# Logits of the next pair of tiles made chunk by chunk between the block groups of the attention product

## What was changed

In slots that have both a product and logits, each logits chunk follows the product of one block group on TensorE, and ScalarE's copies take turns: group k, then chunk k-1. The wait for the loaded queries moves ahead of the first transposes of the tile. In slots with logits alone the order stays as it was.

```diff
 def attend(a):
     pe.wait_ge(kept_ready, per_tile(step, g - 1, a) + 1)
+    if begin:
+        pe.wait_ge(q_loaded[a], 32 * (GROUPS * step + g + 2))
     for k in range(PASSES + 1):
...
         if k >= 1:
...
             last.then_inc(pt_used, 1)
+            if begin:
+                logits(a, k - 1)
-def logits(a):
-    pe.wait_ge(q_loaded[a], 32 * (GROUPS * step + g + 2))
-    for k, (c, n) in enumerate(CHUNKS):
-        i = (a * NC + k) % 2
-        wait(pe, lg_copied, NC * per_tile(step, g + 1, a) + k - 1)
...
+def logits(a, k):
+    c, n = CHUNKS[k]
+    i = (a * NC + k) % 2
+    wait(pe, lg_copied, NC * per_tile(step, g + 1, a) + k - 1)
+    pe.matmul(lg[i][:, 0:n], qh[a][:, :], kt[:, c:c + n], start=True, stop=False)
+    pe.matmul(lg[i][:, 0:n], ql[a][:, :], kt[:, c:c + n], start=False, stop=True).then_inc(lg_done, 1)
...
     if end:
         attend(a)
-    if begin:
-        logits(a)
+    elif begin:
+        pe.wait_ge(q_loaded[a], 32 * (GROUPS * step + g + 2))
+        for k in range(NC):
+            logits(a, k)
...
 # ScalarE
 for k in range(PASSES):
     copy_bank(base + a * PASSES + k, (a * PASSES + k) % 2, min(BLOCKS, NT - k * BLOCKS))
+    if begin and k >= 1:
+        copy_logits(a, k - 1)
...
 if begin:
-    for k, (c, n) in enumerate(CHUNKS):
...
+    for k in range(NC - 1 if end else 0, NC):
+        copy_logits(a, k)
```

More of the change, by code:

```diff
@@ L455, in attend @@
                                 last.then_inc(pt_used, 1)
-                    def logits(a):
-                        pe.wait_ge(q_loaded[a], 32 * (GROUPS * step + g + 2))
-                        for k, (c, n) in enumerate(CHUNKS):
-                            i = (a * NC + k) % 2
-                            wait(pe, lg_copied, NC * per_tile(step, g + 1, a) + k - 1)
-                            pe.matmul(lg[i][:, 0:n], qh[a][:, :], kt[:, c:c + n], start=True, stop=False)
-                            pe.matmul(lg[i][:, 0:n], ql[a][:, :], kt[:, c:c + n], start=False, stop=True).then_inc(lg_done, 1)
+                                if begin:
[6 more added lines that the diff above has]
+                        pe.matmul(lg[i][:, 0:n], ql[a][:, :], kt[:, c:c + n], start=False, stop=True).then_inc(lg_done, 1)
                     for a in range(TILES):
@@ L605, in slot, with copy_logits @@
                                 graph(a, half)
+                    def copy_logits(a, k):
+                        c, n = CHUNKS[k]
+                        m = min(n, N - c)
+                        act.wait_ge(lg_done, NC * per_tile(step, g + 1, a) + k + 1)
+                        act.activation(es[a][:, c:c + m], lg[(a * NC + k) % 2][:, 0:m], ACT.Copy).then_inc(lg_copied, 1)
                     for a in range(TILES):
```

## The program it belongs to

```python
for s in range(STEPS):
    logits = Xa @ W1 @ W2 @ (Xa @ W3).T
    A = softmax(keep_top_p(logits, 0.9))   # by sorting each row
    Xf = Rf @ Xf                           # adjacency over its row sums
    Xb = Rb @ Xb                           # adjacency over its column sums
    Xa = A @ Xa
    Z = Z + (Xf @ U1[s] + Xb @ U2[s] + Xa @ U3[s])
Y = X + Z                                  # then a layer norm, and the input is added
```

## Where the time went without the edit

| what | value |
|---|---|
| median of 3 runs | 2721.86 us (2718.79 to 2722.99) |
| profiled execution: its own time | 2721.55 us |
| its span | 2718.7 us |
| PE busy | 2147.6 us (79%) |
| DVE busy | 2045.1 us (75%) |
| ACT busy | 1254.9 us (46%) |
| chain that ended last | PE 48%, DVE 26%, ACT 9% |
| matmuls `lg` L463 and L464 | 364 each, 168.2 and 140.0 us busy |
| copies `e<-lg` L625 | 364, 190.1 us busy |
| copies `pt<-tr` L589 | 442, 239.2 us busy |
| load `ql<-q_lo`, issue to landing | 2.6 us median |

### Its profile

The page is one execution under the profiler, slowest core; times in us unless marked ns, Lnnn a source line. Parts: engine busy times, 40 slices in busy tenths (PEclk is TensorE's granted clock), DMA queues, the critical chain, the costliest instruction groups (busy, mean ns, idle before and its releaser), DMA issues.

```text
span 2718.7 us, 31649 instructions
## 1 busy us (share of the span) xinstructions
PE 2147.6 (79%) x8542; PEld 1466.4 (54%) x8542; DVE 2045.1 (75%) x5740; ACT 1254.9 (46%) x1684; POOL 118.6 (4%) x171
## 2 busy tenths in 40 slices
PE   2759985899898989236897999595999999998755
PEld 1537764677676767123345556263565566566344
DVE  2387788787887878851588788888887888788873
ACT  3435442555445555004345665362555655654331
POOL 1010000000000000000000000000000000000001
PEclk9979997999999999668998999797999999999877
DMA  5344443344444441002220211111112111211100
GB/s 127 115 106 99 102 92 88 86 104 97 98 104 116 116 115 50 10 2 95 85 79 1 70 38 46 46 36 45 35 41 64 40 48 52 70 31 39 38 16 20
DMA packets 94430, 180.97 MB, mean 67 GB/s; under 512 B 8832, under 2 KB 54336, under 8 KB 94272
## 3 DMA queue, kind: packets, MB, share of 16 engines
q1 hardware_dynamic: 86784, 135.07, 16.5%
q0 software_dynamic: 7488, 44.31, 8.4%
HBM read 158.89 MB, written 20.45 MB: 66 GB/s over the span
## 4 chain that ended last, share of the span: by engine, by line
PE 48%; DVE 26%; ACT 9%; issue 9%; DVEq 4%; DMA 2%; SPq 0%; POOL 0%; ACTq 0%; POOLq 0%
PE ax L453 20%; PE sg L526 11%; DVE e L1147 5%; PE tr L433 5%; DVE w L996 3%; ACT e L625 3%; DVE found L1000 3%; PE lg L463 3%; DVE w L852 2%; PE op L498 2%; ACT pt L589 2%; ACT e L652 2%; PE op L506 1%; PE lg L464 1%; DVEq L777 1%
## 5 line engine op out<-in xcount | busy, mean ns | idle before, releaser
L526 PE MATMUL sg<-feat,slab 128*128 128x257 f32 (+1 forms) x2704 | 896.4, 488 | 44.5 <-DMA slab<-in_adjt 44.5
L526 PEld LDWEIGHTS sg<-feat,slab 128*128 128x128 f32 x2704 | 507.6, 190 | 420.8 <-issue 320.6
L670 ACT ACTIVATE junk<-e,minus_t 128x3327 bf16<-128x3327 f32 x144 | 442.2, 3071 | 265.2 <-DVE minus_t L845 217.7
L589 ACT ACTIVATE pt<-tr 128x512 f32<-128x512 f32 (+1 forms) x442 | 239.2, 558 | 667.1 <-PE tr L433 664.5
L433 PE MATMUL tr<-ident,e 128*128 128x128 f32 x1352 | 210.8, 284 | 259.2 <-DVEq L1165 171.5
L453 PE MATMUL ax<-xa,pt 128*128 128x256 f32 x1352 | 335.6, 395 | 86.6 <-ACT pt L589 86.6
L433 PEld LDWEIGHTS tr<-ident,e 128*128 128x128 f32 x1352 | 174.8, 147 | 301.3 <-DVEq L1165 129.1
L453 PE MATMUL ax<-feat,pt 128*128 128x256 f32 x1352 | 329.4, 389 | 6.3 <-ACT pt L589 6.3
L453 PEld LDWEIGHTS ax<-xa,pt 128*128 128x128 f32 x1352 | 254.8, 198 | 123.4 <-ACT pt L589 53.7
L852 DVE SCALAR_TENSOR_TENSOR w<-e,tx 128x3327 f32<-128x3327 f32 x84 | 309.6, 3686 | 7.6 <-issue 0.5
L453 PEld LDWEIGHTS ax<-feat,pt 128*128 128x128 f32 x1352 | 249.9, 194 | 42.4 <-ACT pt L589 8.4
(11 more groups left out here) (249 smaller groups left out, 1811.3 us busy)
## 6 DMA issues: line engine op xcount, KB each, us to landing
slab<-in_adjt SPq DMA_DIRECT2D x104, 448.0 KB, 3.4
xa<-in_adjt POOLq DMA_DIRECT2D x52, 832.0 KB, 8.7
slab<-in_adjt SPq DMA_DIRECT2D x104, 384.0 KB, 3.2
part_dram<-part SPq DMA_DIRECT2D x26, 256.0 KB, 4.0
part<-part_dram SPq DMA_DIRECT2D x26, 256.0 KB, 3.9
xa<-in_x SPq DMA_DIRECT2D x1, 3328.0 KB, 15.7
qh<-q_hi SPq DMA_DIRECT2D x52, 64.0 KB, 2.4
ql<-q_lo SPq DMA_DIRECT2D x52, 64.0 KB, 2.6
```

What stands on the lines that cost most here:

```text
L526: last = pe.matmul(dst, slab[p % 2][:, b, :], rhs, start=j == 0, stop=step == 0 and j == NT - 1)
L589: act.activation(pt[i][:, 0:blocks * P], tr[i][:, 0:blocks * P], ACT.Copy).then_inc(tr_copied, 1)
L670: act.activation(junk[:, 0:N], es[a][:, 0:N], fn, bias=minus_t[:, a:a + 1], accum_out=into[:, a:a + 1]).then_inc(probed, 1)
```

## Measured

The edit saved 0.76% of the run time.

The kernel takes 2700.47 us (median of 4 runs, 2699.77 to 2703.03) against 2722.43 us before: a ratio of 0.9924, 95% interval 0.9911 to 0.9938, 22 us less. The profiled execution took 2700.29 us, its span is 2698.6 us.

A forecast was written before the change was run, and what follows sets the result against it. The prediction took a ring of VectorE and TensorE waits to bound the first step, VectorE's ring with ScalarE's passes the second. Sum: 2721.9 - 18 (first step) + 6 (later query wait) = 2710 us, range 2694 to 2726.

The forecast's parts named there:

- A tile saves 1.4 us of waiting for copies: Logits interleaved with block groups: each chunk's ScalarE copy runs beside the next 1.7 us group, saving about 1.4 us a tile.
- less 0.3 us where the next tile starts: Deduction of 0.3 us where ScalarE must copy the last chunk before the first block of the next tile.
- 2.2 to 2.5 us a slot: TensorE's forecast saving after the deduction, 2.2 to 2.5 us in each of 11 slots in each step.
- VectorE cannot use all of it; the first step gives 18 us: First step: VectorE's waits for exponentials (20.5 us) and part copies (8.5 us) limit the gain; 18 us expected.
- some logits waits: First step: unsized share of VectorE's waits for logits, counted toward the 18 us expected there.
- The second step is held by VectorE and ScalarE and hardly by TensorE: Second step: VectorE waits 72.3 us for ScalarE's passes; TensorE's possible 25 us saving mostly ends in its own waits.
- The query load becomes a condition of the first block and starts the product 3.3 us later, which costs 6 us: Second step: product starts near 2277.2 instead of 2273.94 us; charged 0.5 us a slot, 6 us, for what reaches VectorE.
- The strongest way to the other side: Later start and lowered TensorE clock delay output copies 2.5 us in 11 slots, step 0 gains 12: 2737 us; slower 0.17.

## Afterwards

### Why the prediction was right

The main cause, outright: in the first step TensorE no longer stands still between logits chunks, so product and logits of a tile take 17.6 us instead of 19.1 us, and VectorE, which waited for what queues behind them, goes on sooner. With six added matmuls that brought TensorE back to the old length, in the new order, the kernel took 2722.4 us, as before the change (2722.5 us).

- *A tile saves 1.4 us of waiting for copies, less 0.3 us where the next tile starts.* The 1.4 us was right: 1.47 us. Logits by themselves ran in two banks, each filled by a pair of matmuls and then emptied by a copy before the next pair. The chain of waits before (start us, us, what) shows one bank's round, 1.42 us from 857.41 to 858.83 us:

```profile
857.41 0.50 PE lg L463
857.91 0.25 PE lg L464
858.18 0.61 ACT e L625
858.83 0.50 PE lg L463
```

  Two chunks took 1.42 us that way, and two pairs by themselves 2 x 0.48 = 0.96 us. Between block groups of 1.73 us the copies have room. The 0.3 us was not there: the first product of the second tile waits 0.25 us for its copy, after as before. So the forecast of 2.2 to 2.5 us a slot was somewhat low; it is 2.9 us.
- *VectorE cannot use all of it; the first step gives 18 us.* TensorE saves 2.9 us in each of 11 slots, 32 us; the first step became 21.2 us shorter in the trace (23.2 us with the change in that step alone, 24.4 us by the medians of that kernel). The forecast named waits of VectorE over the whole run, 20.5 us for exponentials and 8.5 us for output copies, and did not work the 18 us out from them. In the first step these gave 10.0 and 3.3 us; the largest part, 11.3 us, came from the row maxima's wait for copied logits (26.6 to 15.3 us), which the forecast had only as "some logits waits". With the first tile of each pair changed alone, the row maxima's wait fell from 26.6 to 16.8 us; with the second tile alone, the exponentials' wait of 10.0 us was gone. So the path was right, and that 18 us came so close is partly luck. What VectorE could not use is seen on TensorE, which waits for VectorE's kept scores at the start of the product. Its waits in the first step, before:

```profile
PE tr L433 <- DVEq L1165: 75.2, 11, 31.3
...
PE lg L463 <- ACT e L625: 13.9, 66, 0.2
```

  and after:

```profile
PE tr L433 <- DVEq L1174: 87.2, 12, 31.5
```

  The waits of the logits matmuls have left the list, and 12 us of the 32 us has become a longer wait for VectorE.
- *The second step is held by VectorE and ScalarE and hardly by TensorE.* Right: the 72.3 us that VectorE waits there for ScalarE's Relu and Sign passes is the same after, and with the change in the first step alone the kernel took 2698.1 us, no longer than with it in both (2700.5 us).
- *The query load becomes a condition of the first block and starts the product 3.3 us later, which costs 6 us.* The delay is real: in one slot, the product begins 17.5 us earlier than before (2256.42 against 2273.94 us), while VectorE's pass that writes kept scores begins, ahead of it, 21.1 us earlier (2220.14 against 2241.24 us), so it is 3.6 us later in its slot. The price was set too high. It is 1.5 us in the trace: a row maximum starts 0.5 to 0.6 us later in two slots and at most 0.2 us later in the others, where the time saved on the logits behind the late start pays for it.
- *The strongest way to the other side, 2737 us, by output copies delayed 2.5 us in every slot of the second step,* did not happen: VectorE shows no wait for them in the second step's slots that have logits.

Two terms of the sum were thus off to the same side: 18 us for the first step, measured 21.2 us in the trace and 24.4 us by the medians, and 6 us for the second, measured 1.5 us in the trace and 2.4 us by the medians. By the medians that is 6.4 + 3.6 = 10 us, the distance between 2710 us and 2700.5 us but for the 0.6 us by which the kernel before came out above the 2721.9 us that the sum starts from.

The Trainium skill, "Perfetto Trace Analysis", section "Matmuls", says that independent groups should rotate through PSUM banks so that one group's evacuation overlaps the next group's matmuls. The trace agrees and adds a condition: with two banks in rotation TensorE still took 4.5 us for about 3.1 us of matmuls, since filling and emptying a bank (1.42 us) outlasts two pairs (0.96 us); it was other work between the groups that hid the copies.

### What to carry to other kernels

Where short matmul groups take turns in two banks, and a group and its copy together take longer than two groups, put the groups between longer ones whose copies leave the copying engine idle; what that saves is the difference in pace, not the whole group. Before counting it, ask in which stage the engine is waited for: the same edit gave 21 to 24 us in one step of this kernel and cost about 2 us in the other. A wait that moves ahead of the first instruction of a stage must be checked against when its load is issued, not against when it was needed before.

### What was not expected of the hardware

After the longer wait for queries, TensorE starts a slot of the second step at a lower clock; the forecast mentioned a lowered clock only in its outcome of 2737 us. Of the second step (1410 to 2649 us before, 1388 to 2629 us after), the view by stretches gives the busy time of each engine, then the granted clock as a share of 2.4 GHz, here 0.94 before:

```profile
1410.00:2649.00 1239.00, 1055.62 (x3829) 660.23 (x3827) 1030.95 (x2718) 649.85 (x811) 47.84 (x66) 0.94 0.14 43
```

and 0.92 after:

```profile
1388.00:2629.00 1241.00, 1048.08 (x3829) 676.40 (x3827) 1031.79 (x2720) 643.10 (x811) 47.80 (x66) 0.92 0.14 43
```

In the slot at 2273 us, the eight transposes that took 1.04 us right behind the adjacency products take 1.97 us behind 5.36 us of idling, close to the ratio of the two levels, 2.4 and 1.2 GHz; the granted clock was 1.00 there before and is 0.50 after. The Trainium skill, "TensorE: Matmul & The Clock Gate", section "What's actually happening", says that the throttled state is the default and that activity releases it; the trace agrees, with those 1.97 us and a granted clock of 0.73 in the 2.1 us of products behind them.

Before, the transposes came first and an idle time of 2.62 us followed; after, one idle time, twice as long, stands ahead of both. In this slot the lower clock itself was not new: before, it fell on the products behind the idle time, as this stretch of the kernel before shows (columns as above):

```profile
2274.00:2277.00 3.00, 3.00 (x7) 2.46 (x8) 2.34 (x11) 0.38 (x1) 0.00 (x0) 0.50 0.53 134
```

Those first eight products took 3.58 us before and 2.58 us after. What is new is how regular it is. In the eleven slots of this step that have both a product and logits, the first eight transposes took 1.04 us in eight slots before, and 1.94 to 1.97 us in ten after; in the slot at 2081 us the first eight products went from 1.99 to 3.78 us. With the change in the first step alone, the granted clock of the second step was 0.94, as before.
